# A vision tower in fp32: 28 products of constants ahead of the loads, a new order of loads and additions in the opening, and two exchanges at the end of the first feed-forward

## The chip, the cores and the metric

The kernel runs on one core of one Trainium2 chip. The metric is the device time of one execution in microseconds (us). The core has a matrix engine (TensorE, PE in the profile), a vector engine (VectorE, DVE), an activation engine (ScalarE, ACT), GpSimd (POOL) and a queue that issues the loads (SyncE, SP). They run on their own and meet at semaphores.

## The reference

Everything is float32. 32 images of 96 x 96 are cut into patches of 16 x 16 (36 a picture), multiplied by a 768 x 256 weight, and with a class token become 32 x 37 tokens of 256 values. Two layers follow:

```
h = patches(x) @ W_lin.T + b_lin, class token in front, + position_embeddings
h = h + attention0(layernorm(h))         # 16 heads of 64, causal
h = h + ffn0(layernorm(h))               # 256 -> 1024 -> 256
h = h + attention1(layernorm(h)) (+ bo)  # 16 heads of 64
h = h + moe(layernorm(h))                # 8 experts, 256 -> 1024 -> 256, gates from a k-th value
```

The first feed-forward's activation is a piecewise linear GELU between 33 knots, with its input and output rounded to multiples of 1/256. The gates of the last block keep the logits that are not below the 6144th smallest of all.

## The kernel before, in words

Tokens are columns. `h` lies transposed in on-chip memory, two halves of 128 values (`dc` or `KD`) by all tokens. The tokens are worked on in four chunks: chunks 0 to 2 of 336 columns, chunk 3 of 186. A group is three images, 111 columns and a gap.

Most products are made of a high and a low part, each in a reduced form of fp32 (F32R): `high x high`, `high x low` and `low x high`, three instructions of TensorE for one block of 128 x 128. ScalarE writes the high part of a loaded piece (`high_part`), VectorE the rest (`low_part`, or `low_quarter` for a quarter of it); GpSimd does two of them. A piece of weights is 1 MB.

The order of the work is written out by hand for each engine, one Python function an engine, and each engine runs its instructions in that order. SP issues the loads in the order of its loop: piece 0 (the patch weights, in two halves), piece 1 (chunk 0 of the patches, in two halves), the parameters `prm`, the identity, masks and a bias row twice, then chunks 1 to 3, then the weights of the first attention, each into a buffer that a split must have emptied.

*Opening.* TensorE waits for the low parts of both first halves, makes 18 products with them (`embed_part`), 18 with the second halves, and 18 for each half `dc` of the chunks 1, 2 and 3 (`embed`); the first layer norm's mean and variance for chunk 0 stand between those of chunk 1. `emb_mm` counts the finished sums. VectorE adds position embeddings to each sum and writes `h` (`set_h`, three instructions for one half of a chunk, L1180), which raises `h_set`. A sum of the next chunk waits for the addition of the same half of the chunk before. The first layer norm on VectorE is `center`, then three instructions `newton`, then three `apply`; `finish` is the last two together.

*First feed-forward.* `ff_up1(s)` is step `s` of 32, eight a chunk: 6 products and one that adds the bias, into one of four banks of the accumulators. ScalarE copies two of them (`ff_load`), VectorE and ScalarE work out the activation for such a pair (the functions `ff_find` to `ff_round`, L1435 to L1467, 16 pairs), and `ff_down(c, dc)` multiplies the eight rows of chunk `c` by the second weight in full fp32, for each half. It waits for the rounding of the chunk's last pair. `ff_out1(c, dc)` on VectorE, two instructions (L1473, L1476), rounds that sum and adds it to `h`. The mean and the variance of the layer norm for the last chunk, `mean(1, 3)` and `variance(1, 3)`, stand among the steps.

*Second attention.* It begins with eight projections (`project_qk`) of chunk 0, 6 products each; the fifth is the first that uses the key weights. Their sums go round three banks, D0, D1 and O1; the third projection's bank is the one of `ff_down(3, 1)`, so it waits for the first instruction of `ff_out1(3, 1)`. The key weights are piece `FIRST_W + 7`, the value weights `FIRST_W + 8`, the output weights `FIRST_W + 9`; the load of the last one waits for the split of the key weights. `keep_busy` (L710) issues products of the constant matrix `mean_w` with itself in places where TensorE would have none.

Of the kernel before, what the change touches and what calls it, by code (L numbers as in the profile page):

```python
# [9 lines left out]
ALU = mybir.AluOpType  # L10
# [3 lines left out]
P = 128  # L14
B, C, IMG, PATCH = 32, 3, 96, 16
SIDE = IMG // PATCH
TOK = SIDE * SIDE + 1
D = 256
KD = D // P
KF = C * PATCH * PATCH // P  # L20
# [4 lines left out]
KH = FF // P  # L25
# [5 lines left out]
GW = GI * TOK + 1  # L31
MASK_ROWS = TOK + GI
NG = -(-B // GI)
NTOK = [min(GI, B - g * GI) * TOK for g in range(NG)]
# [3 lines left out]
NC = -(-NG // GC)  # L38
CHUNKS = [(c * CW, min(CW, T - c * CW)) for c in range(NC)]
# [44 lines left out]
def vit_tower(nc, x, w_lin, weights, small, ident_in, mask_in, b1_in, out):  # L84
    with ExitStack() as ctx:
# [206 lines left out]
        def w_half(t, k):  # L292

            n = KF * D // 2
            return t[:, k * n:(k + 1) * n]

        def x0_half(t, k):

            n = KF * CHUNKS[0][1] // 2
            return t[:, k * n:(k + 1) * n]  # L300
# [31 lines left out]
        def cols(g):  # L332
            return slice(g * GW, g * GW + NTOK[g])
# [158 lines left out]
        @block.sync  # L492
        def _(sp):
            for i in range(NPIECE):
                if i == V_ATTN0:
                    sp.dma_start(w2f[:, :], weights[i - FIRST_W]).then_inc(v0_in, 16)
                    continue
                if i == W2_FF:
                    sp.wait_ge(*piece_split(V_ATTN0))
                    sp.dma_start(w2f[:, :], weights[i - FIRST_W]).then_inc(w2_in, 16)  # L500
                    continue
                if i >= FIRST_W:
                    sp.wait_ge(*piece_split(RING[ring(i) - 2]))
                if i == 0:
                    src = w_lin
                elif i < FIRST_W:
                    a, w = CHUNKS[i - 1]
                    src = x[:, :, a:a + w]
                else:
                    src = weights[i - FIRST_W]  # L510
                dst = piece_raw(i)
                if i == 0:
                    sp.dma_start(w_half(dst, 0), w_half(src, 0)).then_inc(w_in, 16)
                    dst, src = w_half(dst, 1), w_half(src, 1)
                if i == 1:
                    n = KF // 2
                    sp.dma_start(x0_half(dst, 0).rearrange("p (k n) -> p k n", k=n), src[:, 0:n, :]).then_inc(x0_in, 16)
                    dst, src = x0_half(dst, 1).rearrange("p (k n) -> p k n", k=n), src[:, n:KF, :]
                elif 0 < i < FIRST_W:
                    dst = dst.rearrange("p (k n) -> p k n", k=KF)  # L520
                sp.dma_start(dst, src).then_inc(patch_in[i - 2] if 2 <= i <= 4 else raw_in[ring(i) % 2], 16)
                if i == 1:
                    sp.dma_start(prm[:, :], small).then_inc(small_in, 16)
                    sp.dma_start(ident[:, :], ident_in).then_inc(mats_in, 16)
                    sp.dma_start(maskf, mask_in).then_inc(mats_in, 16)
                    sp.dma_start(b1row[0:1, :], b1_in).then_inc(mats_in, 16)
                    sp.dma_start(b1row[BL:BL + 1, :], b1_in).then_inc(mats_in, 16)
            for c, (a, w) in enumerate(MCHUNKS):
                sp.wait_ge(h_moe, KD * NC * (E - 1) + KD * (c + 1))
                sp.dma_start(out[:, :, a:a + w], h[:, :, a:a + w]).then_inc(stored, 16)  # L530
            sp.wait_ge(stored, 16 * NC)
# [54 lines left out]
        def _(pe):  # L586
# [112 lines left out]
            def attention(l, n):  # L699
# [101 lines left out]
                for u in range(NUNIT + 2):  # L801
# [47 lines left out]
                    if ln_due(l, u - 1):  # L849
                        variance(*ln_due(l, u - 1))  # L850

            pe.wait_ge(w_low, 1)
            pe.wait_ge(x0_low, 1)
            for dc in range(KD):
# [3 lines left out]
            for dc in range(KD):  # L858
                embed_part(0, dc, range(KF // 2, KF), False, True)
            embed(1, 0)  # L860
            pe.wait_ge(consts, 1)
            mean(0, 0)
            embed(1, 1)
            variance(0, 0)
# [6 lines left out]
            for s in range(6, NC * KH):  # L871
                c, m = s // KH, s % KH
                ff_up1(s)
                if (c, m) == (0, KH - 1):
                    mean(1, 3)
                if (c, m) == (1, 4):
                    variance(1, 3)
                if c >= 1 and m == 5:
                    ff_down(c - 1, 0)
                if c >= 2 and m == 1:  # L880
                    ff_down(c - 2, 1)
                if (c, m) == (NC - 1, 3):
                    mean(2, 0)
# [256 lines left out]
        def _(dve):  # L1140
# [11 lines left out]
            def low_part(i):  # L1152
                dve.wait_ge(high_ready, i + 1)
                high, low = piece_place(i)
                nc.vector.tensor_tensor(low, piece_raw(i), high.bitcast(F32), ALU.subtract).then_inc(start_split, 1)
# [8 lines left out]
            def build_masks():  # L1164
                dve.wait_ge(mats_in, 64)
                nc.vector.tensor_copy(masku[:, :], maskf[:, 2, :]).then_inc(masks, 1)
                for l in range(2):
                    for i in range(QH):
                        ins = nc.vector.tensor_copy(maskb[:, l, i, :], maskf[:, l, :])
                ins.then_inc(masks, 1)  # L1170

            def set_h(c):
                for dc in range(KD):
                    if c == 1 and dc == 1:
                        build_masks()
                    dve.wait_ge(emb_mm, KD * c + dc + 1)
                    for g in GROUPS[c]:
                        ni = NTOK[g] // TOK
                        a = g * GW - CHUNKS[c][0]
                        ins = nc.vector.tensor_tensor(  # L1180
                            h[:, dc, cols(g)].rearrange("p (i n) -> p i n", n=TOK),
                            BD[dc][:, a:a + NTOK[g]].rearrange("p (i n) -> p i n", n=TOK),
                            addT[:, dc:dc + 1, :].to_broadcast([P, ni, TOK]), ALU.add)
                    ins.then_inc(h_set, 1)

            def center(n, c):
                a, w = CHUNKS[c]
                dve.wait_ge(ln_mean[n], c + 1)

                if before(n, c):  # L1190
                    n0, c0 = before(n, c)
                    dve.wait_ge(ln_out[n0], c0 + 1)
                mean = BLN[:, 0:w].rearrange("p (a n) -> p a n", a=1).to_broadcast([P, KD, w])
                nc.vector.tensor_tensor(xc[:, :, 0:w], h[:, :, a:a + w], mean,
                                        ALU.subtract).then_inc(ln_xc[n], 1)
# [25 lines left out]
            def apply(n, c, root):  # L1221

                a, w = CHUNKS[c]
                dve.wait_ge(dve_line, root)
                x2 = xc[:, :, 0:w]
                rb = rs[:, 0:w].rearrange("p (a n) -> p a n", a=1).to_broadcast([P, KD, w])
                link(nc.vector.tensor_tensor(x2, x2, rb, ALU.mult))
                link(nc.vector.tensor_copy(xn[:, 0, :, a:a + w], x2))
                nc.vector.tensor_tensor(xn[:, 1, :, a:a + w], x2, xn[:, 0, :, a:a + w].bitcast(F32),
                                        ALU.subtract).then_inc(ln_out[n], 1)  # L1230

            def finish(n, c):
                apply(n, c, newton(n, c))
# [20 lines left out]
            for k in range(KD):  # L1254
# [4 lines left out]
            nc.vector.memset(h[:, :, 0:(NG - 1) * GW].rearrange("p k (g n) -> p k g n", n=GW)[:, :, :, GW - 1:GW],  # L1259
                             0.0)  # L1260

            low_part(2)
            dve.wait_ge(params, 3)
            set_h(0)
            low_part(3)
            center(0, 0)
            set_h(1)
            low_part(4)
            finish(0, 0)
            set_h(2)  # L1270
            low_part(FIRST_W)
            set_h(3)
            low_part(FIRST_W + 1)

            def clear_gaps():
# [193 lines left out]
            def ff_out1(c, dc):  # L1469
                a, w = CHUNKS[c]  # L1470
                dve.wait_ge(ff2_mm, KD * c + dc + 1)
                t = probs[:, :, :].rearrange("p s n -> p (s n)")[:, 4 * CW:4 * CW + w]
                nc.vector.tensor_scalar(t, BO[dc][:, 0:w], prm[:, S_B2F + dc:S_B2F + dc + 1], MAGIC_Y, ALU.add,  # L1473
                                        ALU.add).then_inc(ff2_ev, 1)
                dve.wait_ge(ff2_ev, KD * c + dc + 1)
                nc.vector.scalar_tensor_tensor(h[:, dc, a:a + w], t, MAGIC_Y, h[:, dc, a:a + w], ALU.subtract,  # L1476
                                               ALU.add).then_inc(h_ff, 1)
                dve.wait_ge(h_ff, KD * c + dc + 1)
# [30 lines left out]
            root = newton(2, 0)  # L1509
            ff_out1(NC - 2, 1)  # L1510
            apply(2, 0, root)
            for k in range(SPLITS):
                low_quarter(FIRST_W + 7, k)
            for dc in range(KD):
                ff_out1(NC - 1, dc)
            attention(1)
            move_logits(1)
            center(3, 3)
# [187 lines left out]
```

## Time and profile before

| | |
|---|---|
| three timed runs | 957.35, 957.4, 958.52 us; median 957.4 |
| profiled execution | 958.55 us, its span 956.8 us |
| TensorE matmuls | 922.3 us busy, 96% of the span, 7105 records |
| VectorE | 575.1 us, 60% |
| ScalarE | 546.1 us, 57% |
| GpSimd | 155.6 us, 16% |

The span runs from the first to the last instruction of the one profiled execution; the time of an execution has a little around it. Busy times are sums over an engine's instructions. Matmuls are pipelined and the ends of their records are modelled, so two neighbouring groups overlap by some tenths of a us; the distance between starts is the better measure. An instruction in full fp32 shows as two records, one of F32R as one.

### The profile page before, as it was taken

Reading aid. Unit: us, or ns where it says so; the run is one execution under the profiler, and the core shown is the slowest. Engines: PE = TensorE matmul, PEld = TensorE weight load, DVE = VectorE, ACT = ScalarE, POOL = GpSimd, SP = SyncE. Lnnn points to the kernel's source line nnn. Section 1 sums busy time; section 2 is a strip of 40 time slices with the busy share of each in tenths; the row PEclk is TensorE's granted clock in tenths of the full one; section 3 lists DMA queues with packets and bytes.
Section 4 is the critical chain, followed back from the end, with each engine's and each line's share of the span. In section 5 each row is a group of like instructions: output and inputs, shape, how many; then the busy total and the mean of one; then the engine's idle time right before and its main releaser. Section 6 shows DMA issues by size and latency. Waiting matters only on the chain.

```text
span 956.8 us, 18575 instructions
## 1 busy us (share of the span) xinstructions
PE 922.3 (96%) x7105; PEld 857.4 (90%) x7105; DVE 575.1 (60%) x1251; ACT 546.1 (57%) x1571; POOL 155.6 (16%) x173
## 2 busy tenths in 40 slices
PE   5999999999898999999999999999999999999997
PEld 5878888888877878888889999999999999999997
DVE  4666574758999574765656778544364534554333
ACT  4665464637675754655654745665566646565442
POOL 0232121311000221221210000620111101111012
PEclk9999999999999999999999999999999999999999
DMA  9310000001100210000002011202020111100001
GB/s 332 132 47 1 1 2 1 2 2 45 45 1 1 88 45 1 2 1 1 2 1 89 1 46 48 85 1 89 2 88 1 46 45 45 45 1 1 1 14 39
DMA packets 8796, 34.46 MB, mean 36 GB/s; under 512 B 642, under 2 KB 5122, under 8 KB 5380
## 3 DMA queue, kind: packets, MB, share of 16 engines
q1 hardware_dynamic: 8708, 33.28, 9.7%
q8 instruction: 56, 0.92, 0.4%
q14 instruction: 32, 0.26, 0.1%
HBM read 32.06 MB, written 1.22 MB: 35 GB/s over the span
## 4 chain that ended last, share of the span: by engine, by line
PE 47%; issue 33%; DVE 9%; POOL 6%; ACT 3%; DMA 1%; POOLq 0%; SPq 0%; DVEq 0%; ACTq 0%
PE D L579 17%; PE O L579 11%; POOL h L363 4%; PE T L766 4%; PE O L780 4%; PE S L755 3%; PE S L579 3%; PE D L601 2%; PE S L749 1%; PE O L695 1%; POOL h L375 1%; DVE probsT L1341 1%; PE T L637 1%; PE T L624 1%; DMA raw<-in_x 1%
## 5 line engine op out<-in xcount | busy, mean ns | idle before, releaser
L1584 DVE TENSOR_TENSOR hid<-work,hid 128x300 fp32r<-128x300 f32 (+1 forms) x256 | 135.2, 555 | 179.4 <-ACT hid L1133 179.3
L579 PE MATMUL O<-hid,wslot 128*128 128x300 f32 (+3 forms) x1680 | 239.9, 301 | 0.0
L579 PEld LDWEIGHTS O<-hid,wslot 128*128 128x128 f32 x1680 | 232.4, 188 | 0.6
L579 PE MATMUL D<-xn,wslot 128*128 128x300 f32 (+3 forms) x1368 | 220.9, 307 | 0.0
L579 PEld LDWEIGHTS D<-xn,wslot 128*128 128x128 f32 x1368 | 197.5, 189 | 3.7
L1129 ACT ACTIVATE work<-D,prm 128x300 f32<-128x300 f32 (+1 forms) x128 | 66.4, 519 | 167.8 <-PE D L579 167.5
L1024 ACT ACTIVATE probs<-S,negmax 111x111 f32<-111x111 f32 (+1 forms) x352 | 117.5, 359 | 53.8 <-DVE negmax L1326 53.6
L558 POOL TENSOR_TENSOR probs<-probs,rsum 111x444 f32<-111x444 f32 (+1 forms) x88 | 80.9, 920 | 368.9 <-DVE rsum L1334 368.9
L579 PE MATMUL S<-xn,wslot 128*128 128x300 f32 (+3 forms) x864 | 134.1, 302 | 0.0
L579 PEld LDWEIGHTS S<-xn,wslot 128*128 128x128 f32 x864 | 123.4, 189 | 0.1
L363 POOL TENSOR_TENSOR h<-h,work 128x300 f32<-128x300 f32 (+1 forms) x56 | 49.3, 900 | 284.3 <-DVE work L1603 284.3
L1326 DVE TENSOR_REDUCE negmax<-S 111x4 f32<-111x444 f32 (+1 forms) x88 | 52.6, 600 | 64.9 <-PE S L755 64.8
L1024 ACT ACTIVATION_READ_ACCUMULATOR probs<-S,negmax 111x1 f32 (+1 forms) x352 | 75.7, 215 | 0.0
L1129 ACT ACTIVATE work<-S,prm 128x300 f32<-128x300 f32 (+1 forms) x128 | 67.3, 525 | 3.6 <-DVE hid L1584 1.4
L1014 ACT ACTIVATE work<-D 128x336 f32<-128x336 f32 (+1 forms) x84 | 36.1, 430 | 54.9 <-PE D L579 54.8
L1133 ACT ACTIVATE hid<-S,prm 128x300 fp32r<-128x300 f32 (+1 forms) x128 | 66.7, 521 | 0.0
L1133 ACT ACTIVATE hid<-D,prm 128x300 fp32r<-128x300 f32 (+1 forms) x128 | 65.7, 513 | 0.0
L1161 DVE TENSOR_TENSOR wslot<-raw,wslot 128x512 fp32r<-128x512 f32 x84 | 58.2, 708 | 4.2 <-ACT wslot L974 4.1
L1341 DVE COPY probsT<-T 111x444 f32<-111x444 f32 (+1 forms) x88 | 53.0, 603 | 7.6 <-PE T L766 6.7
L766 PEld LDWEIGHTS T<-ident,probs 111*111 111x111 f32 (+1 forms) x352 | 42.5, 170 | 16.8 <-issue 6.7
L766 PE MATMUL T<-ident,probs 111*111 111x111 f32 (+1 forms) x352 | 51.5, 269 | 4.3 <-DVE probsT L1341 3.3
L579 PE MATMUL D<-wslot,xn 128*111 128x512 f32 (+1 forms) x192 | 52.2, 407 | 0.0
(179 smaller groups left out, 1160.6 us busy)
## 6 DMA issues: line engine op xcount, KB each, us to landing
raw<-in_moe SPq DMA_DIRECT2D x16, 1024.0 KB, 4.8
raw<-in_attn SPq DMA_DIRECT2D x7, 1024.0 KB, 4.8
work<-in_x SPq DMA_DIRECT2D x2, 1008.0 KB, 8.4
w2f<-in_attn SPq DMA_DIRECT2D x1, 1024.0 KB, 12.5
raw<-in_ffn SPq DMA_DIRECT2D x1, 1024.0 KB, 4.8
w2f<-in_ffn SPq DMA_DIRECT2D x1, 1024.0 KB, 5.1
raw<-in_x SPq DMA_DIRECT2D x2, 504.0 KB, 6.0
out<-h SPq DMA_DIRECT2D x3, 300.0 KB, 2.8
```

Of the source, the lines that this page charges most:

```text
L363: nc.gpsimd.tensor_tensor(h[:, dc, a:a + w], h[:, dc, a:a + w], moe_y(j)[:, 0:w], ALU.add).then_inc(h_moe, 1)
L558: nc.gpsimd.tensor_tensor(pr, pr, rb, ALU.mult).then_inc(p_norm[l], 1)
L579: mm = pe.matmul(psum, a, b, start=(first and k == 0), stop=(k == 3 * n - 1))
L766: mm = pe.transpose(BT[0][0:nt, i * GW:i * GW + nt], probs[0:nt, q % 4, i * GW:i * GW + nt], ident[0:nt, 0:nt])
L780: mm = pe.matmul(BO[0][r * DH:(r + 1) * DH, i * GW:i * GW + nt], v_half(u)[0:nt, k * DH:(k + 1) * DH], probsT[0:nt, r, i * GW:i * GW + nt] ...
L1024: nc.scalar.activation(probs[0:nt, q % 4, i * GW:i * GW + nt], BS[q % 2][0:nt, i * GW:i * GW + nt], ACT.Exp, bias=negmax[0:nt, k:k + 1], a ...
L1129: nc.scalar.activation(moe_g(s)[:, 0:w], BH[s % 4][:, 0:w], ACT.Gelu_apprx_tanh, bias=bias).then_inc(m_gelu, 1)
L1133: nc.scalar.activation(moe_hid(s, 0), BH[s % 4][:, 0:w], ACT.Gelu_apprx_tanh, bias=bias).then_inc(m_high, 1)
L1161: nc.vector.tensor_tensor(low[:, sl], piece_raw(i)[:, sl], high.bitcast(F32)[:, sl], ALU.subtract).then_inc(dve_split if k == SPLITS - 1 e ...
L1326: nc.vector.tensor_reduce(negmax[0:nt, k:k + QH], BS[q % 2][0:nt, 0:QH * GW].rearrange("p (h n) -> p h n", h=QH)[:, :, 0:nt], AX_X, ALU.ma ...
L1341: nc.vector.tensor_copy(probsT[0:nt, q % 2, :].rearrange("p (h n) -> p h n", h=QH)[:, :, 0:nt], BT[0][0:nt, 0:QH * GW].rearrange("p (h n) ...
L1584: nc.vector.tensor_tensor(moe_hid(s, 1), moe_g(s)[:, 0:w], moe_hid(s, 0).bitcast(F32), ALU.subtract).then_inc(m_hid, 1)
```

## The change

There are four edits.

- TensorE: 28 products of `mean_w` with itself (full fp32, 128 columns, into bank O0) ahead of the first wait for data. They wait for `mean_w` alone. The wait for `consts` ahead of the first mean goes.
- SP: the first half of chunk 0 is loaded between the halves of the patch weights, and chunk 1 ahead of the identity, masks and bias rows.
- VectorE in the opening: `set_h` takes one half at a time. The additions for chunk 0 stand ahead of and behind the low part of chunk 1; one for chunk 1 stands ahead of `center`; one for chunk 2 stands between `newton` and `apply`.
- The first feed-forward: on TensorE `mean(1, 3)` comes two steps later, and `ff_down(c, 0)` one step later for the chunks 0 and 1. On VectorE the two `ff_out1` of the last chunk stand ahead of the four quarters of the key weights' split.

```diff
@@ sync, the loads @@
                 if i == 0:
+                    n, w0 = KF // 2, CHUNKS[0][1]
                     sp.dma_start(w_half(dst, 0), w_half(src, 0)).then_inc(w_in, 16)
+                    sp.dma_start(x0_half(piece_raw(1), 0).rearrange("p (k n) -> p k n", k=n),
+                                 x[:, 0:n, 0:w0]).then_inc(x0_in, 16)
                     dst, src = w_half(dst, 1), w_half(src, 1)
                 if i == 1:
                     n = KF // 2
-                    sp.dma_start(x0_half(dst, 0).rearrange("p (k n) -> p k n", k=n), src[:, 0:n, :]).then_inc(x0_in, 16)
...
                 if i == 1:
                     sp.dma_start(prm[:, :], small).then_inc(small_in, 16)
+                if i == 2:
                     sp.dma_start(ident[:, :], ident_in).then_inc(mats_in, 16)
@@ tensor @@
+            pe.wait_ge(consts, 1)
+            for _ in range(28):
+                pe.matmul(BO[0][:, 0:P], mean_w[:, :], mean_w[:, :], start=True, stop=True)
             pe.wait_ge(w_low, 1)
             pe.wait_ge(x0_low, 1)
...
-                if (c, m) == (0, KH - 1):
+                if (c, m) == (1, 1):
                     mean(1, 3)
                 if (c, m) == (1, 4):
                     variance(1, 3)
-                if c >= 1 and m == 5:
+                if c >= 1 and m == (5 if c == NC - 1 else 6):
                     ff_down(c - 1, 0)
@@ vector @@
+            dve.wait_ge(params, 3)
+            set_h(0, 0)
             low_part(2)
-            dve.wait_ge(params, 3)
-            set_h(0)
+            set_h(0, 1)
             low_part(3)
+            set_h(1, 0)
             center(0, 0)
-            set_h(1)
+            build_masks()
+            set_h(1, 1)
             low_part(4)
-            finish(0, 0)
-            set_h(2)
+            root = newton(0, 0)
+            set_h(2, 0)
+            apply(0, 0, root)
+            set_h(2, 1)
             low_part(FIRST_W)
-            set_h(3)
+            set_h(3, 0)
+            set_h(3, 1)
             low_part(FIRST_W + 1)
...
+            for dc in range(KD):
+                ff_out1(NC - 1, dc)
             for k in range(SPLITS):
                 low_quarter(FIRST_W + 7, k)
-            for dc in range(KD):
-                ff_out1(NC - 1, dc)
```

VectorE in the opening, from its additions for chunk 0 on, before. `hid` takes the parts of the patches, `work` and `vbuf` are where chunks 1 to 3 land, `h<-D,addT` is three additions of one half.

```order
L1155 TENSOR_TENSOR hid<-work,hid 128x2016
L1180 TENSOR_TENSOR h<-D,addT 128x111 x6
L1155 TENSOR_TENSOR hid<-work,hid 128x2016
L1194 TENSOR_TENSOR xc<-h,T 128x672
L1180 TENSOR_TENSOR h<-D,addT 128x111 x3
L1166 CAST masku<-probsT 128x112
L1169 CAST maskb<-probsT 128x112 x8
L1180 TENSOR_TENSOR h<-D,addT 128x111 x3
L1155 TENSOR_TENSOR hid<-vbuf,hid 128x1116
```

The same place after the change:

```order
L1182 TENSOR_TENSOR h<-D,addT 128x111 x3
L1160 TENSOR_TENSOR hid<-work,hid 128x2016
L1182 TENSOR_TENSOR h<-D,addT 128x111 x3
L1160 TENSOR_TENSOR hid<-work,hid 128x2016
L1182 TENSOR_TENSOR h<-D,addT 128x111 x3
L1196 TENSOR_TENSOR xc<-h,T 128x672
L1171 CAST masku<-probsT 128x112
L1174 CAST maskb<-probsT 128x112 x8
L1182 TENSOR_TENSOR h<-D,addT 128x111 x3
L1160 TENSOR_TENSOR hid<-vbuf,hid 128x1116
```

The first three additions moved ahead of the low part of chunk 1, and those for the first half of chunk 1 ahead of `xc`, the center.

VectorE at the end of the first feed-forward, before: the last row of the layer norm's `apply`, the four quarters of the key weights, the outputs of chunk 3 (186 columns), the value weights' quarters.

```order
L1229 TENSOR_TENSOR xn<-xc,xn 128x2x336
L1161 TENSOR_TENSOR wslot<-raw,wslot 128x512 x4
L1473 TENSOR_SCALAR probs<-O,prm 128x186
L1476 SCALAR_TENSOR_TENSOR h<-probs,h 128x186
L1473 TENSOR_SCALAR probs<-O,prm 128x186
L1476 SCALAR_TENSOR_TENSOR h<-probs,h 128x186
L1161 TENSOR_TENSOR wslot<-raw,wslot 128x512 x4
```

And after:

```order
L1231 TENSOR_TENSOR xn<-xc,xn 128x2x336
L1481 TENSOR_SCALAR probs<-O,prm 128x186
L1484 SCALAR_TENSOR_TENSOR h<-probs,h 128x186
L1481 TENSOR_SCALAR probs<-O,prm 128x186
L1484 SCALAR_TENSOR_TENSOR h<-probs,h 128x186
L1166 TENSOR_TENSOR wslot<-raw,wslot 128x512 x8
```

The four instructions of the outputs now follow `xn`, and the eight quarters stand behind them in one row.

## Rows read from the trace of the kernel before

**Rows 1.** The page: busy time by engine, and the loads of the attention weights.
```profile
PE 922.3 (96%) x7105; PEld 857.4 (90%) x7105; DVE 575.1 (60%) x1251; ACT 546.1 (57%) x1571; POOL 155.6 (16%) x173
...
raw<-in_attn SPq DMA_DIRECT2D x7, 1024.0 KB, 4.8
```

**Rows 2.** Timeline, opening: start us, us, engine, line, operation, [idle before].
```profile
0.73 0.20 POOL L535 MEMSET mean_w<- 128x128 f32 x1 [0.29 <-POOLq L1695]
...
7.24 1.04 ACT L979 ACTIVATE hid<-raw 128x1008 fp32r<-128x1008 f32 x1 [2.43 <-DMA raw<-in_x]
...
8.31 1.21 DVE L1238 TENSOR_TENSOR hid<-raw,hid 128x1008 fp32r<-128x1008 f32 x1 [2.51 <-ACT hid L979]
...
12.78 1.89 ACT L974 ACTIVATE hid<-work 128x2016 fp32r<-128x2016 f32 x1 [2.84 <-DMA work<-in_x]
...
14.70 2.26 DVE L1155 TENSOR_TENSOR hid<-work,hid 128x2016 fp32r<-128x2016 f32 x1 [2.77 <-ACT hid L974]
...
18.10 0.63 DVE L1180 TENSOR_TENSOR h<-D,addT 128x111 f32<-128x111 f32 x3 [0.60 <-PE D L601]
...
31.88 4.23 PE L601 MATMUL D<-hid,wslot 128*128 128x186 f32 x36 [0.43 <-DVE h L1180]
```

**Rows 3.** The chain of waits, opening: start us, us, what.
```profile
9.67 11.18 PE D L601 x54
...
21.98 2.80 PE D L601 x18
```

**Rows 4.** Windows of the opening: busy us (records) by engine, PEclk, DMA share, GB/s.
```profile
7.22:12.76 5.54, 3.09 (x11) 3.12 (x12) 3.62 (x8) 2.71 (x3) 0.00 (x0) 1.00 1.06 377
9.67:15.20 5.53, 5.53 (x20) 5.53 (x21) 2.76 (x8) 2.68 (x3) 0.00 (x0) 1.00 1.08 381
15.20:20.85 5.65, 5.65 (x37) 5.65 (x36) 3.70 (x8) 2.66 (x2) 0.00 (x0) 1.00 1.03 420
```

**Rows 5.** Timeline, TensorE: products of constants in the second attention.
```profile
504.60 1.38 PE L710 MATMUL O<-mean_w 128*128 128x128 f32 x10
505.74 0.44 PE L579 MATMUL O<-hid,wslot 128*128 128x186 f32 x2
```

**Rows 6.** First feed-forward: one window, then timelines of TensorE and VectorE.
```profile
246.00:254.00 8.00, 7.32 (x48) 7.04 (x46) 8.00 (x16) 5.55 (x9) 0.00 (x0) 1.00 0.00 1
...
245.37 0.90 PE L628 MATMUL T<-h,mean_w 128*128 128x186 f32 x4 [1.81 <-DVE h L1359]
...
252.23 1.09 PE L579 MATMUL S<-xn,wslot 128*128 128x336 f32 x6
254.14 4.79 PE L695 MATMUL O<-work,w2f 128*128 128x336 f32 x16 [0.82 <-DVE work L1467]
...
261.68 0.51 DVE L1435 TENSOR_SCALAR probs<-probs 128x672 int32<-128x672 int32 x1 [0.48 <-ACT probs L1076]
...
290.66 4.79 PE L695 MATMUL O<-work,w2f 128*128 128x336 f32 x16 [1.19 <-DVE work L1467]
```

**Rows 7.** Start of the second attention: timeline, and last a row of the chain.
```profile
307.11 2.49 DVE L1161 TENSOR_TENSOR wslot<-raw,wslot 128x512 fp32r<-128x512 f32 x4
...
307.41 2.15 PE L579 MATMUL D<-xn,wslot 128*128 128x336 f32 x12
...
309.52 0.40 DVE L1473 TENSOR_SCALAR probs<-O,prm 128x186 f32<-128x186 f32 x1
...
309.63 0.33 SPq L521 DMA_DIRECT2D raw<-in_attn  x1
...
310.81 1.20 PE L579 MATMUL O<-xn,wslot 128*128 128x336 f32 x6 [1.25 <-DVE probs L1473]
311.18 2.50 DVE L1161 TENSOR_TENSOR wslot<-raw,wslot 128x512 fp32r<-128x512 f32 x4
...
317.03 1.90 ACT L974 ACTIVATE wslot<-raw 128x2048 fp32r<-128x2048 f32 x1
...
312.01 1.85 PE D L579 x12
```

More of the change, by code:

```diff
@@ L860, in _ @@
             embed(1, 0)
-            pe.wait_ge(consts, 1)
             mean(0, 0)
@@ L1170, in build_masks, with set_h @@
                 ins.then_inc(masks, 1)
-            def set_h(c):
-                for dc in range(KD):
[L1174 to L1184, printed above, removed]
+            def set_h(c, dc):
+                dve.wait_ge(emb_mm, KD * c + dc + 1)
+                for g in GROUPS[c]:
+                    ni = NTOK[g] // TOK
+                    a = g * GW - CHUNKS[c][0]
+                    ins = nc.vector.tensor_tensor(
+                        h[:, dc, cols(g)].rearrange("p (i n) -> p i n", n=TOK),
+                        BD[dc][:, a:a + NTOK[g]].rearrange("p (i n) -> p i n", n=TOK),
+                        addT[:, dc:dc + 1, :].to_broadcast([P, ni, TOK]), ALU.add)
+                ins.then_inc(h_set, 1)
             def center(n, c):
@@ L1511, in _ @@
             apply(2, 0, root)
+            for dc in range(KD):
+                ff_out1(NC - 1, dc)
             for k in range(SPLITS):
                 low_quarter(FIRST_W + 7, k)
-            for dc in range(KD):
-                ff_out1(NC - 1, dc)
             attention(1)
```

## The prediction

> **What bounds the kernel now.** I read the page first: TensorE is busy for 96% of the span [rows 1], so the end moves only where its instruction stream gets shorter, starts earlier, or loses a wait. Then the timeline of the three places that the diff touches. The profiled execution took 958.55 us, of which 956.8 are the span and 1.75 lie around it; the median of the three timed runs is 957.4, 1.15 below. The sum below is a difference and is taken off either.
>
> *Opening.* ScalarE's copy of the first half of chunk 0 starts at 7.24, VectorE's low part takes 8.31 to 9.52 [rows 2], and TensorE's first product starts at 9.67, the first work it has. 54 products take 11.18 us, while 18 like them take 2.80 later, 0.156 us each [rows 3]. The windows say where the excess is: 20 records in the 5.53 us from 9.67, 37 in the next 5.65 [rows 4]. At 0.156 us each, 54 products would take 8.4 us; the excess of 2.8, at an extra 0.156 for a slow one, is 18 products at 0.311, or about 5.5 us. So TensorE, idle until 9.67, works for 5.5 us at half its speed, the lower of its levels (1.2 of 2.4 GHz). The granted clock in these windows is 1.00 all the same; this column does not show it, the product times do. After that the stream has no gap to 31.44, where it waits 0.43 us for an addition into h [rows 2].
>
> *End of the first feed-forward.* VectorE is busy 8.00 of 8.00 us between 246 and 254 while TensorE is busy 7.32 [rows 6]. TensorE waits 1.81 us for a mean at 245.37, 0.82 for the first down product at 254.14, 1.19 at 290.66; VectorE waits once, 0.48 us at 261.68 for ScalarE, which waits for TensorE behind that down product [rows 6].
>
> *Start of the second attention.* VectorE does four quarters of a weight split from 307.11, and only then, from 309.52, the last chunk's outputs; the third projection needs their bank and stands still for 1.25 us, until 310.81 [rows 7].
>
> **Products of constants.** They read mean_w, written 0.73 to 0.93 [rows 2], so I put their start at 1.0. Each is two records; ten records took 504.60 to 505.74, 0.228 us an instruction at full clock [rows 5], 0.456 at half by the ratio above. If the slow stretch is as long as the one in rows 4, 5.5 us hold 12 of the 28 and the other 16 take 3.65: they end at 10.15. Bounds: all fast 7.4, all slow 13.8. I take 10.1, since the one slow stretch of this trace is 5.5.
>
> **Loads.** The first half of chunk 0 goes ahead of 393 KB of the patch weights. At the 377 GB/s after 7.22 [rows 4] that is 1.04 us, and a little more at a queue that is only filling; I take 1.1, between 0.5 and 1.6, so ScalarE starts at 6.1, the low part ends at 8.4 and the data is ready at 8.55 instead of 9.67. The constants then are what the first product waits for, not the data. The second halves follow on both engines, two copies and two low parts as long as those of the first halves, so they are through near 11, before TensorE wants them at 10.1 + 18 x 0.156 = 12.9. Chunk 1 goes ahead of identity, masks and bias rows, 240 KB by their shapes, 0.6 us at 377 GB/s: it lands at 12.1 instead of 12.76, and its high part is ready at 14.0 instead of 14.67. Bounds 0 and 1.0. The masks come later behind it; they are read after 23 us, and the loads of that stretch are through by then.
>
> **The opening's new order on VectorE.** The addition for half 0 now stands in front of chunk 1's low part. It needs 27 products: 10.1 + 27 x 0.156 = 14.3, the addition takes 0.63 [rows 2], so the low part starts at 15.0 and not at 14.0 when its data is there: this order costs 0.9 us here. It ends at 15.0 + 2.26 = 17.3 (16.96 before), and the next 18 products run 17.4 to 20.25. Before, they ended at 20.85 [rows 3], as TensorE reached them only at 18.05. Gain 0.6; TensorE idles from 10.1 + 36 x 0.156 = 15.7 to 17.4. From there mean, variance and 54 products follow back to back as before. Chunk 2's low part stands behind the second addition (17.3 to 17.9) and ends at 17.9 + 2.26 = 20.2; it is wanted behind 18 more products, after 20.25 + 2.8. The addition for chunk 2 now stands ahead of the three normalising instructions, so the wait of 0.43 at 31.88 goes, with the pipeline's 0.17 of restart; what is late next, the second addition, ends behind them near 31.7, and its 18 products are wanted at 33. Opening: 1.2 us. Bounds: 0, if the constants end at 11.3 or later, and 2.2, if they end before the data (8.55: then chunk 1's data decides, low part 14.05 to 16.3, products done at 19.25, 1.6 + 0.6). GpSimd's splits at 38.9 and 45.9 and the weights' loads hang on VectorE's splits and on ScalarE's moves, which shift along, so I expect them to hold nothing back.
>
> **Order in the feed-forward.** Moving the mean behind two more steps removes the 1.81 wait on TensorE, but VectorE sets the pace there and has no gap until 261.68. The mean's place costs nothing, since VectorE reads it only two pairs later in its own order. With the down product one step later, that step (some 1.1 us [rows 6]) is done in the 0.82 wait, the sums that ScalarE waits for end 0.8 sooner, and VectorE's 0.48 goes. The later waits of TensorE, the one at 290.66 among them, are on VectorE and so move by 0.48, no more. Worth 0.5. Bounds 0 and 0.9, the whole of TensorE's wait at 254.14. The step itself takes no bank that is not free by then: two pairs of banks go round, and ScalarE reads them a pair ahead of VectorE.
>
> **Outputs in front of splits.** The four instructions of the outputs take 309.52 to 311.18, 1.66 us; they would run 307.1 to 308.75, with the third projection's bank free at about 308.4, before TensorE has done the two ahead of it. The 1.25 goes, and a restart of some 0.1. The split then ends at 308.75 + 2.49 = 311.25. Its weights are wanted by the fifth projection, four of 0.93 [rows 7] after 307.4: 311.15, so 0.1 is given back. The load behind that split is issued at 311.25 instead of 309.63 [rows 7]; with 4.8 us to landing [rows 1] it is there at 316.05, and ScalarE wants it at 317.03 - 1.35 = 315.7, so the first exponentials may be 0.2 late, half of it felt. Worth 1.15. Bounds 0.6 and 1.5.
>
> **Sum.** 1.2 + 0.5 + 1.15 = 2.85: 958.55 to 955.7 for a profiled execution, 957.4 to 954.5 for the median.
>
> **A rule against this change.** TensorE now stands still from 15.7 to 17.4, right after its clock rose. In the trace a wait of 1.81 us that ended at 245.37 left it high: six products of 336 columns behind it take 1.09 us with the pipeline's end, and TensorE is full but for the named wait [rows 6]. The Trainium skill (TensorE: Matmul & The Clock Gate, "HAM oscillation") says that waits for loads between bursts of products can put the clock back to the low level each time. By that rule the products after 17.4 would be slow again; by the row they would not.
>
> **Rivals.**
> - *The constants outlast what they gain.* They end at 11.3 or later and the opening gives nothing: 1.65 is left, 955.8. For: every instruction is two passes and the slow stretch is known from one start. Against: this takes a slow stretch of 7.8 us. Half of it, with an end at 10.7, is as likely as that. 0.16.
> - *The clock rises early.* The constants end before the data: opening 2.2, 953.5. For: a start at 1.0 may meet a rise sooner than the start at 9.67. Against: it needs a slow stretch under 2.4 us, or under 4 for half of the gain. 0.14.
> - *The clock falls in the new idle* (the rule above): 5.5 us at half speed cost 2.8 and leave nothing of the 2.85: 957.4. The wait ahead of 245.37 speaks against it. 0.05.
> - *Slower: products of constants don't raise the clock.* Then all 28 run at 0.456 and end at 13.8, 18 products behind them are slow (5.6 us), 18 fast (2.8): chunk 0 is done at 22.2 instead of 18.05. 4.1 lost, 0.6 and 1.65 gained: 959.3. It decides once the 36 products end 2.25 us later than before. For: no row shows such products alone on a cold engine. Against: they keep it as busy as any. 0.04.
> - *The exchange at the second attention is paid back* by the late weights: 0.3 instead of 1.15, 955.4. 0.03.
>
> **How the numbers follow.** The forecast has 0.58, with a range of its own from 953.5 to 955.5. Less than 0.2%, 1.9 us, can't be told from no change, so faster means below 955.5: nearly all of the forecast's cases, the early clock, and a third of the rest on that side, 0.77. Within 0.2%: 0.18. Slower: 0.05. The range from 953.1 to 956.2 takes in the bounds of the opening with the others at their values.
>
> **What would show it.** The 28 products from 1.0 with their spacing halving on the way, ending at 10; 36 products behind them all at 0.156; 18 more from 17.4; no wait before the products of chunk 3; these starting at 30.7 instead of 31.88. In the feed-forward no VectorE wait before the eighth pair and the last down products 0.5 us closer to its start; at the second attention the third projection 1.25 closer to the second. I am wrong if products behind the constants are slow, if the constants end past 11.3, or if the gap from one place is filled by a new one at the next.

## The result and the profile after

The changed kernel takes 954.75 us (median of 7 runs, 953.97 to 955.59) against 957.98 for the kernel before (7 runs, 957.35 to 958.52). The ratio is 0.9969, with an interval of 0.9957 to 0.998: 3.2 us or 0.3% faster. The forecast was 2.85 us. The profiled execution has a span of 953.3 us against 956.8. One execution of the kernel e4_outs below, its profiled one, took 1127 us at a mean granted clock of 0.75; it is left out of that kernel's times.

The page, engines, after:

```profile
PE 928.5 (97%) x7161; PEld 863.6 (91%) x7161; DVE 575.9 (60%) x1251; ACT 546.8 (57%) x1571; POOL 155.5 (16%) x173
```

TensorE is busy for 6 us more and has 56 records more, the 28 products of constants [rows 1]. The timeline of the opening after, to be read against [rows 2] (columns as there):

```profile
0.99 9.19 PE L857 MATMUL O<-mean_w 128*128 128x128 f32 x56 [0.99 <-POOL one_r L540]
...
5.31 1.04 ACT L984 ACTIVATE hid<-raw 128x1008 fp32r<-128x1008 f32 x1 [0.49 <-DMA raw<-in_x]
...
6.39 1.21 DVE L1240 TENSOR_TENSOR hid<-raw,hid 128x1008 fp32r<-128x1008 f32 x1 [0.58 <-ACT hid L984]
...
9.93 5.80 PE L604 MATMUL D<-hid,wslot 128*128 128x336 f32 x36
...
11.00 1.89 ACT L979 ACTIVATE hid<-work 128x2016 fp32r<-128x2016 f32 x1 [1.96 <-DMA work<-in_x]
...
14.47 0.63 DVE L1182 TENSOR_TENSOR h<-D,addT 128x111 f32<-128x111 f32 x3 [3.76 <-PE D L604]
15.02 2.24 DVE L1160 TENSOR_TENSOR hid<-work,hid 128x2016 fp32r<-128x2016 f32 x1
...
17.32 3.06 PE L604 MATMUL D<-hid,wslot 128*128 128x336 f32 x18 [1.58 <-DVE hid L1160]
...
25.01 9.96 PE L604 MATMUL D<-hid,wslot 128*128 128x336 f32 x72
...
34.80 2.05 PE L582 MATMUL D<-xn,wslot 128*128 128x336 f32 x12
```

The constants end at 9.93, where the first real product starts, and the 36 real products behind them take 5.8 us, 0.16 each: all at full clock. The data for the first of them was there at 6.39 + 1.21 = 7.6. Chunk 1's high part was done at 12.89, but its low part starts at 15.02, because it stands behind an addition that waits 3.76 us for TensorE. TensorE then idles 1.58 us until 17.32. From 25.01 on chunks 2 and 3 are one row of 72 records: the wait of 0.43 in [rows 2] is gone. The first projection starts at 34.80; it started at 35.95 before, so the opening gave 1.15 us.

First feed-forward and second attention, timeline after, to be read against [rows 6, 7]:

```profile
244.40 0.79 PE L631 MATMUL T<-h,mean_w 128*128 128x186 f32 x4
...
253.23 4.68 PE L698 MATMUL O<-work,w2f 128*128 128x336 f32 x16
...
259.56 0.49 DVE L1475 TENSOR_SCALAR work<-vbuf 128x672 f32<-128x672 f32 x1
259.98 0.49 DVE L1443 TENSOR_SCALAR probs<-probs 128x672 int32<-128x672 int32 x1
...
305.37 0.41 DVE L1481 TENSOR_SCALAR probs<-O,prm 128x186 f32<-128x186 f32 x1
...
305.67 2.13 PE L582 MATMUL D<-xn,wslot 128*128 128x336 f32 x12
...
307.64 1.09 PE L582 MATMUL O<-xn,wslot 128*128 128x336 f32 x6
...
314.21 0.40 PE L752 MATMUL S<-maskb,masku 40*111 40x444 bf16 x2 [0.63 <-ACT work L1019]
```

The mean and the down product carry no wait any more (two shorter ones, 0.71 at 248.04 and 0.98 at 252.05, stand between them), and VectorE's eighth pair (259.98, was 261.68) follows without one: 1.70 earlier, 1.14 of it there already at 240, so 0.56 here. The third projection starts at 307.64 instead of 310.81. That is 3.17 us earlier, of which 1.74 stood already at its layer norm (the split of [rows 7] began at 307.11, the outputs in its place begin at 305.37), so the outputs gave 1.43. The profiles of e1_open, e9_ff_order and e11_mean, which lack this edit, keep a wait of 1.25 or 1.26 at that projection. At the first scores 3.07 is left (314.21 against 317.28). The last addition into h on GpSimd is 3.10 us earlier (949.51 against 952.61), so nothing is gained or lost in between. The other 0.4 of the two spans lies behind it, in the last store.

### The profile page after: what moved, and what is told of

It reads as the page before. It is cut to its first block, busy times and chain, and to the rows that moved or that the text cites. A ratio compares the mean times of both kernels' runs of the same rounds, so it can differ in the third digit from the quotient of the medians.

```text
span 953.3 us, 18686 instructions
## 1 busy us (share of the span) xinstructions
PE 928.5 (97%) x7161; PEld 863.6 (91%) x7161; DVE 575.9 (60%) x1251; ACT 546.8 (57%) x1571; POOL 155.5 (16%) x173
## 4 chain that ended last, share of the span: by engine, by line
PE 49%; issue 33%; DVE 8%; POOL 6%; ACT 3%; POOLq 0%; DVEq 0%; ACTq 0%
PE D L582 17%; PE O L582 11%; POOL h L363 4%; PE O L783 4%; PE T L769 4%; PE S L758 3%; PE S L582 3%; PE D L604 2%; PE O L698 2%; PE S L752 1%; PE O L857 1%; DVE probsT L1349 1%; ACT probs L1029 1%; POOL h L375 1%; PE T L640 1%
```

## The experiments

All were timed beside the kernel before, whose median was 957.8 to 958.0 in all of them. The ratio is taken over all executions and need not be that of the two medians.

| kernel | median us | ratio to before, interval |
|---|---|---|
| e1_open, opening alone | 956.95 | 0.9989, 0.998 to 0.9998 |
| e4_outs, outputs alone | 956.73 | 0.9986, 0.9977 to 0.9995 |
| e9_ff_order, feed-forward order alone | 957.0 | 0.999, 0.9981 to 0.9999 |
| e11_mean, mean's move alone | 958.66 | 1.0007, 0.9998 to 1.0016 |
| e2_no_const, changed without constants | 955.31 | 0.9971, 0.9959 to 0.9982 |
| e3_low_first, changed, low part first | 954.02 | 0.9956, 0.9943 to 0.997 |
| e5_n20, changed with 20 constants | 953.42 | 0.9951, 0.9939 to 0.9964 |
| e10_n12, changed with 12 constants | 953.39 | 0.9958, 0.9945 to 0.997 |
| e8_loads, changed, of the opening the loads only | 954.42 | 0.9964, 0.9952 to 0.9977 |
| e6_mean_back, changed, mean in its old place | 956.18 | 0.9977, 0.9968 to 0.9986 |
| e7_down_back, changed, down products in their old place | 955.35 | 0.9973, 0.9962 to 0.9983 |
| e12_fill, e6_mean_back with 7 constants in the wait | 954.52 | 0.9965, 0.9952 to 0.9979 |

### Each place alone

```diff
 e1_open (from after), and the outputs behind the split again
-                if (c, m) == (1, 1):
+                if (c, m) == (0, KH - 1):
                     mean(1, 3)
...
-                if c >= 1 and m == (5 if c == NC - 1 else 6):
+                if c >= 1 and m == 5:
 e4_outs (from before): ff_out1(NC - 1, dc) ahead of low_quarter(FIRST_W + 7, k)
 e9_ff_order (from before): mean(1, 3) at (1, 1), ff_down at m == 6 for c < NC - 1
```

> The kernel before with the whole new opening (constants, loads, order of the additions) and neither of the two edits at the end of the first feed-forward. If the three places add up, as the two traces say (1.15 us at the first projections, 0.6 at the last layer norm, 1.4 at the third projection of the second attention), this gains 1.15 us: about 956.8 against 957.95, with the first projection starting at 34.8. Rival, the places depend on each other through the POOL and DMA chains: anything under 0.6 or over 1.7.

> The kernel before with the last chunk's outputs ahead of the split of the key weights, nothing else. Theory: the wait of 1.25 us at the third projection goes with its restart, 1.4 us: 956.55 against 957.95; the later load of the output weights is hidden. Rival, it costs part of that back at the first exponentials: 0.6 to 1.0.

> The kernel before with both moves on TensorE in the first feed-forward (the mean two steps later, the down products of chunks 0 and 1 one step later), nothing else. By the traces of before and after these give 0.6 us: 957.4 against 958.0. By the timed runs what is left of 3.23 after the opening alone (0.86) and the outputs alone (0.99) is 1.4: 956.6. The difference would be the fall of the granted clock behind the old mean wait, which is in the profiled executions of e1_open and e6_mean_back, but not in that of the kernel before.

Measured: 0.86, 1.08 and 0.92 us by the medians. Their sum is 2.9 against 3.2 for the whole; each ratio is known to 0.9 us or so, so the three places add up as far as this can tell, and none of them is the whole. e4_outs has no trace that can be read beside the others, so the 1.43 of the outputs stands on the pair of before and after. e9_ff_order's profile shows its third projection at 310.76 in an execution whose opening was 0.5 us late, which agrees with the 0.56 read above; the timed 0.92 can't be told from it.

e1_open's profile shows something that the prediction did not have: the granted clock falls in the first feed-forward. That is taken up below.

### What the opening's gain is made of

```diff
 e2_no_const
             pe.wait_ge(consts, 1)
-            for _ in range(28):
-                pe.matmul(BO[0][:, 0:P], mean_w[:, :], mean_w[:, :], start=True, stop=True)
 e3_low_first
-            set_h(0, 0)
             low_part(2)
+            set_h(0, 0)
             set_h(0, 1)
 e5_n20 and e10_n12
-            for _ in range(28):
+            for _ in range(20):      # 12
 e8_loads: no constants, and in VectorE's opening low_part(2), set_h of chunk 0,
 low_part(3), center, set_h of chunk 1, low_part(4), finish, as before
```

> The changed kernel without its 28 products of constants. Theory A, the prediction's: a clock that is already up when the data comes is worth having. Theory B, read off the changed trace: the data is ready at 7.6 while the constants occupy TensorE to 10.18, so half of the fast time is given away. Without them the first product starts at 7.75; at 0.311 us for 5.5 us and 0.156 after, 27 products end at 7.75 + 5.6 + 9 x 0.156 = 14.75 instead of 14.4, so the added wait in front of chunk 1's low part is 0.35 longer and the whole is 0.3 to 0.4 slower than the changed kernel: 955.1. If the constants carried the opening's gain, it would lose 1.2 or more: 956 and above.

Measured 955.31, 0.6 above the changed kernel, which is inside the interval of either. The chain of waits of e2_no_const in the opening (start us, us, what):

```profile
1.18 4.29 DMA raw<-in_x
...
7.92 5.73 PE D L604 x27
...
13.75 0.63 DVE h L1180 x3
14.38 2.17 DVE hid L1158
...
16.60 3.05 PE D L604 x18
```

Without a single product of constants chunk 1's products start at 16.60 in this execution, earlier than the 17.32 of the changed kernel. Here the products turned fast early, 27 of them in 5.73 us. The six timed runs spread over 2.4 us, 954.34 to 956.72; the changed kernel's seven spread over 1.6. So on top of the new loads 28 constants bring some 0.6 us, near what theory B has, and a little evenness. Without them the data is used when it comes, at 7.8 instead of 9.52, and that does about as much as a start at full clock. In the changed kernel the two overlap: its first product waits for the constants (9.93) and not for the data (7.6). No run has the constants with the old loads. By the rows their data, at 9.52 [rows 2], would be there before the constants end, so they might give nearly the same gain; this is argued and not shown.

> The changed kernel with the low part of chunk 1 ahead of the addition for the first half of chunk 0 again. In the changed trace chunk 1's high part is done at 12.89 and the low part waits for the addition until 15.02. Theory: that order is the bound. Low part 12.9 to 15.2, addition to 15.8, chunk 1's products from 16.0 instead of 17.32, with TensorE's idle time of 1.6 down to 0.2: 1.3 us faster than the changed kernel, 953.4. Rival: VectorE is full from there on and passes nothing on, the products of chunk 1 start earlier but the first projection stays at 34.8: no change, 954.7.

Timeline of e3_low_first:

```profile
12.72 2.26 DVE L1160 TENSOR_TENSOR hid<-work,hid 128x2016 fp32r<-128x2016 f32 x1 [2.28 <-ACT hid L979]
...
14.90 1.17 DVE L1182 TENSOR_TENSOR h<-D,addT 128x111 f32<-128x111 f32 x6
...
15.67 3.01 PE L604 MATMUL D<-hid,wslot 128*128 128x336 f32 x18 [0.69 <-DVE h L1182]
...
33.11 2.05 PE L582 MATMUL D<-xn,wslot 128*128 128x336 f32 x12
```

Chunk 1's products start at 15.67, 1.65 us before the changed kernel's, and the first projection at 33.11, 1.69 us before. Not all of this is the order. In this execution the constants end at 9.17, 0.76 before those of the changed kernel's profile, and with the addition in front such a shift arrives whole: in the profile of e12_fill (below), which has the changed kernel's opening, they end at 8.73 and chunk 1's products start at 16.12, both 1.20 earlier. So an end at 9.17 gives 16.56 with the changed kernel's order, and the low part in front gives the other 0.9. The timed runs gain 0.7. The rival (VectorE passes nothing on) falls: the shift arrives whole.

> The changed kernel with 20 products of constants instead of 28. Theory: with 28 they outlast the data (ready at 7.6) and each of the last ones costs its 0.23 us on the path: the first real product at about 8.4 instead of 9.93, the 27th done at 12.7 to 13.0, VectorE's addition then the low part until 15.5, chunk 1's products from 15.7 instead of 17.3, 1.6 us faster in the profile, 953.2 to 953.6 in the timed runs. Rival: with fewer constants the clock has not risen when they end in part of the executions, and the slow products that then follow cost as much as is saved: the median stays at 954.7 or the runs spread more.

> The changed kernel with 12 products of constants. They end at 1.0 + 12 x 0.456 = 6.4, ahead of the data (7.6), with TensorE idle in between. Theory A: the clock is up by about 8 all the same and the data sets the pace: chunk 1's products from 15.4 as with 20, 953.4. Theory B: the pause delays the rise, part of the 36 real products run at 0.311, the kernel lies between 20 and no constants (953.4 and 955.3) and its runs spread as those without constants do (2.4 us against 0.4).

Timeline of e5_n20:

```profile
0.99 7.30 PE L857 MATMUL O<-mean_w 128*128 128x128 f32 x40 [0.99 <-POOL one_r L540]
8.05 5.81 PE L604 MATMUL D<-hid,wslot 128*128 128x336 f32 x36
15.43 3.05 PE L604 MATMUL D<-hid,wslot 128*128 128x336 f32 x18 [1.57 <-DVE hid L1160]
```

Eight constants fewer, and the first real product starts 1.9 us earlier, all 36 still fast. The runs lie between 953.09 and 953.5, 1.3 us below the changed kernel and all of them below its fastest (953.97): with e3_low_first the most even and in the mean (953.3) the best of all that was run, and one number away from the changed kernel. With 12 the median is the same (953.39), and the runs split: 952.94, 953.29, 953.39 and twice 954.7. Its profiled execution has a pause of 1.39 us between constants and data, and the 36 products behind are fast all the same; the two slower runs have no trace, so theory B for them is likely and not shown.

> The changed kernel without the products of constants and with VectorE's old order in the opening: of the opening's change only the order of the loads is left, with both edits of the feed-forward. Theory: the loads carry the opening's gain. First product at 7.9; with a slow stretch of 3 to 5.6 us the 36 products end between 14.9 and 16.2; the low part of chunk 1 runs 13.0 to 15.3, the additions 15.3 to 16.5, the products of chunk 1 from 16.2, and the wait of 0.43 ahead of chunk 3 is back with its restart, 0.6. So the first projection starts near 34.3, 0.5 earlier than in the changed kernel: 954.2. Rival, the constants and the order carry it: 955.9.

Timeline of e8_loads:

```profile
7.78 11.20 PE L604 MATMUL D<-hid,wslot 128*128 128x336 f32 x54 [7.78 <-DVE hid L1238]
...
30.01 4.23 PE L604 MATMUL D<-hid,wslot 128*128 128x186 f32 x36 [0.44 <-DVE h L1180]
34.08 2.05 PE L582 MATMUL D<-xn,wslot 128*128 128x336 f32 x12
```

The same 11.2 us for 54 products as in [rows 3], slow ones included, the same wait ahead of chunk 3, and yet 954.42: the order of the loads alone is worth what the whole opening is worth. The opening's other two parts, 28 constants and the new order on VectorE, bring nothing more. Without constants the new order costs 0.9 (955.31 in e2_no_const against 954.42), as the first addition holds the low part; the constants give 0.6 of it back, though they hold the data up by 2.3 us.

### The mean's place, and the clock

```diff
 e6_mean_back (from after)
-                if (c, m) == (1, 1):
+                if (c, m) == (0, KH - 1):
                     mean(1, 3)
...
 e7_down_back (from after)
-                if c >= 1 and m == (5 if c == NC - 1 else 6):
+                if c >= 1 and m == 5:
 e11_mean (from before): mean(1, 3) at (1, 1)
 e12_fill (from after)
-                if (c, m) == (1, 1):
+                if (c, m) == (0, KH - 1):
+                    for _ in range(7):
+                        pe.matmul(BO[0][:, 0:P], mean_w[:, :], mean_w[:, :], start=True, stop=True)
                     mean(1, 3)
```

> The changed kernel with the mean for the last chunk back in its old place, the down products in the new one. The prediction says this place costs nothing, since VectorE sets the pace: 954.7, and the first projection of the second attention as in the changed kernel (0.6 us of gain in the feed-forward kept). Rival, from the execution of the opening alone, in which the granted clock fell to 0.50 for 3.4 us behind TensorE's wait of 1.81 us for this mean: where it falls, up to 0.4 us are lost, and the median is 0.1 to 0.4 higher.

> The changed kernel with the two down products back behind the sixth step, the mean in the new place. Theory: the down product is what gives the 0.5 us, by ending VectorE's wait ahead of the eighth pair; without it that wait of 0.48 us is back and the kernel is 0.5 to 0.6 slower, 955.3. Rival: the mean's move alone brings TensorE far enough ahead and the gain stays.

e7_down_back lost 0.6 as expected, and VectorE's wait ahead of the eighth pair is back. From its timeline:

```profile
252.65 4.79 PE L698 MATMUL O<-work,w2f 128*128 128x336 f32 x16 [1.91 <-DVE work L1475]
...
260.18 0.51 DVE L1443 TENSOR_SCALAR probs<-probs 128x672 int32<-128x672 int32 x1 [0.46 <-ACT probs L1081]
```

e6_mean_back lost 1.4, where the prediction had 0. Timeline of e6_mean_back behind the mean's wait, and VectorE's eighth pair:

```profile
244.24 0.90 PE L631 MATMUL T<-h,mean_w 128*128 128x186 f32 x4 [1.81 <-DVE h L1367]
...
245.12 1.47 PE L582 MATMUL S<-xn,wslot 128*128 128x336 f32 x6
...
246.66 1.89 PE L582 MATMUL S<-xn,wslot 128*128 128x336 f32 x6
...
261.01 0.51 DVE L1443 TENSOR_SCALAR probs<-probs 128x672 int32<-128x672 int32 x1 [0.93 <-ACT probs L1081]
```

Its windows (columns as in [rows 4]; the granted clock is the third number from the end):

```profile
245.60:249.00 3.40, 3.40 (x14) 3.40 (x14) 3.40 (x7) 2.56 (x4) 0.00 (x0) 0.50 0.02 5
249.00:252.00 3.00, 3.00 (x21) 3.00 (x20) 3.00 (x6) 2.65 (x6) 0.00 (x0) 1.00 0.01 3
```

Behind the wait of 1.81 us the granted clock is 0.50 for 3.4 us, the lower level, and six products take 1.89 us instead of 1.09. TensorE's down product starts at 254.65, at 253.23 in the changed kernel, and VectorE waits 0.93 for the pair behind it. The same fall stands in e1_open's profile, behind the same wait, and not in that of the kernel before, whose wait was as long. The Trainium skill (TensorE: Matmul & The Clock Gate, "HAM oscillation") says that waits for loads between bursts of products can put the clock back. Here the wait is one for VectorE, and the clock falls behind it in two of three profiles. The prediction weighed this for the new idle time in the opening, where it did not happen (the 18 products behind 17.32 take 2.9 us), and passed by the feed-forward, where it did.

That left two readings of the 1.4: the clock, or TensorE being later at its next steps. e12_fill keeps the place and the wait and only fills it.

> e6_mean_back (the changed kernel with the mean in its old place, 956.2) with 7 products of constants ahead of that mean, 7 x 0.228 = 1.6 us of TensorE's wait of 1.81 us. They do no work and don't shorten the wait. If the loss of e6 comes from the clock that falls behind a standing TensorE, it is gone: 954.7 to 954.9 as the changed kernel, granted clock 1.00 from 240 to 255. If the loss comes from the place itself (TensorE arriving 1.8 us later at its next steps), it stays: 956.2.

Timeline of e12_fill, and its windows:

```profile
241.05 1.72 PE L881 MATMUL O<-mean_w 128*128 128x128 f32 x14
243.02 0.90 PE L631 MATMUL T<-h,mean_w 128*128 128x186 f32 x4 [0.24 <-DVE h L1369]
```

```profile
240.00:245.00 5.00, 4.76 (x35) 4.57 (x35) 5.00 (x10) 2.97 (x5) 0.00 (x0) 1.00 0.53 203
245.00:250.00 5.00, 5.00 (x34) 5.00 (x34) 5.00 (x10) 3.94 (x7) 0.00 (x0) 1.00 0.00 0
```

954.52: the loss of 1.4 is gone, the clock stays at 1.00, and the mean still waits for its data. The early opening of this profile is not the reason. Counted from the first projection, VectorE's eighth pair starts 225.19 us later here (33.58 to 258.77), 225.18 in the changed kernel (34.80 to 259.98) and 226.21 in e6_mean_back (34.80 to 261.01): the 1.03 that the fall costs there is gone whole. One of e6_mean_back's own 11 runs took 954.26, the others lie between 955.42 and 956.4; the one would fit an execution without the fall, but it has no trace. So the place costs nothing, as predicted, and the idle time costs through the clock.

> The kernel before with only the mean for the last chunk two steps later. In e7_down_back the mean's move without the down products gave nothing at the third projection against the kernel before, in a profile without a fall of the clock. Theory A: it is worth nothing at all, 958.0. Theory B: the old wait of 1.81 us lets the clock fall in many of the executions of the kernel before, and 0.4 us go with it (the loss in e1_open's profile): 957.6.

The median is 958.66, 0.7 above the kernel before, but the interval of the ratio, 0.9998 to 1.0016, just takes in no change: theory A's "worth nothing" can't be excluded by the times, theory B's gain is not there. The 11 runs spread from 957.13 to 960.01, those of the kernel before from 957.05 to 958.72. The profiled execution, 959.41, shows what neither theory had. One window of e11_mean, and from its timeline the down product and VectorE's eighth pair:

```profile
254.00:257.50 3.50, 3.50 (x7) 2.08 (x7) 3.50 (x7) 2.57 (x4) 0.00 (x0) 0.52 0.00 0
```

```profile
253.76 6.48 PE L695 MATMUL O<-work,w2f 128*128 128x336 f32 x16 [1.92 <-DVE work L1467]
...
262.99 0.51 DVE L1435 TENSOR_SCALAR probs<-probs 128x672 int32<-128x672 int32 x1 [2.16 <-ACT probs L1076]
```

With the mean moved and the down product left, TensorE has its long pause, 1.92 us, ahead of the down product, and the clock falls there. It falls onto eight fp32 products of 0.56 us each at full clock, which take 6.48 us together; in e7_down_back, behind a pause of 1.91 and without a fall, they take 4.79. VectorE then waits 2.16 instead of 0.48, and its eighth pair starts 227.46 us behind the first projection (35.53 to 262.99), 225.73 in the kernel before. The two moves are a pair: each alone leaves one pause of 1.8 to 1.9 us at which the clock can fall; together they leave pauses of 0.71 and 0.98.

## Why the prediction was right or wrong

The time, 954.75 for 954.5, and the sum, 3.2 for 2.85, came out, and each of the three places near its term: opening 1.15 for 1.2, feed-forward 0.56 for 0.5, outputs 1.43 for 1.15. Some of this is luck. The kernel before took 957.98 in the timed runs and not the 957.4 from which the forecast counts, so the two times lie closer than the two gains. And the opening's 1.15 is that of one execution: with the same 28 constants and the same opening the first real product starts at 8.73, 9.56, 9.84, 9.93 and 9.96 in five profiles. Inside the terms four steps missed: the loads, the cost of VectorE's new order, the mean's place and the restart at the outputs.

- *Products of constants.* They end at 9.93 (10.1 was taken). All 28 at 0.228 would take 6.4 us and they take 8.9; at 0.456 for a slow one about 11 are slow (12 were taken), as worked out from the slow stretch and the spacing of [rows 4, 5].
- *Loads, mis-sized.* Taking 393 KB from in front of the first half was put at 1.1 us: it was 1.93 (7.24 to 5.31). Taking 240 KB from in front of chunk 1 was put at 0.6: it was 1.78 (12.78 to 11.00). Both lie outside their bounds, 1.6 and 1.0. The new loads are also more even: ScalarE's first copy starts at 5.20 to 5.72 in ten profiles with them, and at 6.73, 7.24 and 8.17 in three with the old ones. Bytes over the mean rate leave out when a load is issued: SP issues chunk 1 at 3.18 and not at 5.36, as the four issues that stood in front (identity, masks, two bias rows) took 2.1 us of its queue. How much of the 1.78 this explains was not tested. Neither shift reached the end, for in the changed kernel the data is not what TensorE waits for.
- *The opening's new order, mis-sized.* The addition ahead of the low part was put at 0.9 us of delay; with the data earlier it is 2.1 (12.89 to 15.02). The sum stayed right because the low part's start was tied to the constants and not to the data. The gain was credited to a start at full clock. That is what the changed kernel's rows show, but it was not needed: e8_loads has neither the constants nor the new order and is no slower (954.42).
- *"The mean's place costs nothing."* Right only while the clock stays up. e6_mean_back lost 1.4 us by it. The step read from one trace that a wait of 1.81 us leaves the clock high; in two other profiles, e1_open and e6_mean_back, it did not. The edit's worth is that it removes a pause at which the clock can fall. How often the kernel before has the fall is open; its one profile has none.
- *Outputs in front of splits.* The restart was larger than taken: 1.43 at the third projection, of which 0.1 is given back at the fifth, where TensorE's weight load waits 0.21 for the split of the key weights at 309.59, as said. The late load of the output weights cost nothing that can be seen: the first scores, the steps behind and the end keep 3.07 to 3.11.
- *Rivals.* The constants did outlast the data, by 2.3 us, without eating up the gain. Products of constants do raise the clock, as the 36 fast products behind them show, so the slower rival is out. The clock did not fall in the new idle of 1.58 us.

## What to carry to other kernels

A warm-up of the matrix engine has to end when the data comes, not later: 20 products instead of 28 were worth 1.3 us more, and moving the loads alone was worth as much as loads, warm-up and new order together. Where two edits of one stretch remove the same wait, try each alone before crediting either. Before crediting an edit that removes an idle pause with nothing because another engine sets the pace, look at the granted clock behind that pause in several executions. A wait of 1.8 us on TensorE was harmless in one profile and cost 1.4 us in the median of another kernel; spread such pauses or fill them.

## What the runs showed of the hardware

The granted clock fell to 0.50 for 3.4 us behind a pause of 1.81 us (e1_open, e6_mean_back) and to 0.52 in the mean of 3.5 us behind one of 1.92 (e11_mean), and not behind pauses of 1.81 and 1.91 in the kernel before and in e7_down_back. Behind pauses of 0.98 and 0.71 it did not fall, nor behind those of 1.58 and 1.77 in the openings of the changed kernel and e10_n12, where the 18 products that follow take 3.06 us. Small products of a constant matrix with itself, in full fp32, raise the clock (the changed kernel's 36 products behind them take 5.80 us, and 7.11 in e2_no_const) and keep it up (e12_fill) like real ones. The first load's arrival differs between executions of one and the same opening: TensorE's first product starts at 9.16, 9.67 and 10.60 in three profiles with the old loads (e11_mean, before, e9_ff_order). Of these 1.4 us 0.9 are left where the products of chunk 3 start (31.47, 31.88, 32.40).
